# Moving six expert-tile steps in between the last two routers and the tile table

### What does this kernel compute?

```python
x = x + ga * attn_ref(layernorm(x) * (1 + ca) + sa)      # x: (4, 1024, 128)
h = layernorm(x) * (1 + cb) + sb
logits = h @ router_W + router_b                         # 8 experts
probs  = softmax(logits); top1 = argmax(probs)
gates  = one_hot(top1) * probs
hid    = relu(h @ W1[e] + b1[e])                         # 128 -> 512, for each expert e
y      = hid @ W2[e] + b2[e]                             # 512 -> 128
x = x + gb * sum_e gates[e] * y[e]
```

### What was edited?

On each of TensorE, VectorE and ScalarE the loop over the halves ends earlier, and what it did in its last rounds is written out, with the steps `early(1)` and on put between its pieces. TensorE does `early(1)` to `early(5)` before the last count, where before it did `early(0)` and `early(1)`; `early(1)` there now also waits for the last residual (`x1_d`). VectorE does `early(2)` to `early(5)` before `table_a` and `early(6)` between `table_a` and `table_b`; before, all of these stood behind `table_b`. ScalarE does `early(2)` to `early(4)` between the last routers' pieces. No operation is added or dropped, and the queues of SyncE and GpSimd are as they were.

VectorE:

```diff
-            for m in range(-1, HALVES + 2):
+            for m in range(-1, HALVES):
 
                 run_at(m - 1, bias2)
-                if m == HALVES:
-                    dve.wait_ge(S["ld_b"], 16)
-                    dve.wait_ge(S["b1_ok"], 1)
-                    early = early_steps(dve, tile_step)
-                    early(0)
-                    early(1)
...
                 run_at(m + 2, gelu_in)
+                if m == HALVES - 1:
+                    dve.wait_ge(S["ld_b"], 16)
+                    dve.wait_ge(S["b1_ok"], 1)
+                    early = early_steps(dve, tile_step)
+                    early(0)
+                    early(1)
                 router_at(m, router_a)
...
+            bias2(HALVES - 1)
+            early(2)
+            router_b(len(GROUPS) - 2)
+            place(len(GROUPS) - 2)
+            early(3)
+            router_a(len(GROUPS) - 1)
+            early(4)
+            router_b(len(GROUPS) - 1)
+            place(len(GROUPS) - 1)
+            early(5)
             table_a()
+            early(6)
             table_b()
-            for n in range(2, EARLY):
+            for n in range(7, EARLY):
                 early(n)
             late_steps(dve, tile_step)
```

TensorE:

```diff
-            for m in range(-1, HALVES + 1):
+            for m in range(-1, HALVES - 1):
...
-                if m == HALVES - 1:
-                    pe.wait_ge(S["ld_w1"], 16)
-                    pe.wait_ge(S["ld_w2"], 16)
-                    early(1)
                 run_at(m + 1, lambda u: sims(u, (1,)))
                 router_at(m, rank)
                 run_at(m + 1, lambda u: sims(u, (2, 3)))
-                if m == HALVES - 2:
-                    pe.wait_ge(S["rnb_d"], HALVES)
-                    early = early_steps(pe, tile_step)
-                    early(0)
+            pe.wait_ge(S["rnb_d"], HALVES)
+            early = early_steps(pe, tile_step)
+            early(0)
+            gated(HALVES - 1)
+            turn_xn2(HALVES - 2)
+            turn_h2(HALVES - 2)
+            pe.wait_ge(S["ld_w1"], 16)
+            pe.wait_ge(S["ld_w2"], 16)
+            pe.wait_ge(S["x1_d"], HALVES)
+            early(1)
+            router(len(GROUPS) - 2)
+            early(2)
+            rank(len(GROUPS) - 2)
+            turn_xn2(HALVES - 1)
+            early(3)
+            router(len(GROUPS) - 1)
+            turn_h2(HALVES - 1)
+            early(4)
+            rank(len(GROUPS) - 1)
+            early(5)
             pe.wait_ge(S["pl_d"], len(GROUPS))
             pe.wait_ge(S["hots_d"], len(GROUPS))
             pe.matmul(p_count, ones_h[:, :], hot_sum[:, :], start=True, stop=True).then_inc(S["cnt_d"], 1)
-            for n in range(2, EARLY):
+            for n in range(6, EARLY):
                 early(n)
             late_steps(pe, tile_step)
```

ScalarE:

```diff
-            for m in range(-1, HALVES + 3):
+            for m in range(-1, HALVES):
...
-                if m == HALVES + 1:
-                    early(1)
...
                 router_at(m - 1, router_exp)
+                run_at(m - 1, normed2)
                 if m == HALVES - 1:
                     act.wait_ge(S["ld_w1"], 16)
                     early = early_steps(act, tile_step)
                     early(0)
-                run_at(m - 1, normed2)
...
+            row_gates(HALVES - 3)
+            h2_rows(HALVES - 2)
+            early(1)
+            router_exp(len(GROUPS) - 2)
+            normed2(HALVES - 1)
+            early(2)
+            h2T_out(HALVES - 1)
+            early(3)
+            row_gates(HALVES - 2)
+            router_exp(len(GROUPS) - 1)
+            h2_rows(HALVES - 1)
+            early(4)
+            row_gates(HALVES - 1)
+            for n in range(5, EARLY):
                 early(n)
             late_steps(act, tile_step)
```

### Where does the old version spend its time?

The page is one execution under the profiler, slowest core; times in us unless marked ns, Lnnn a source line. Parts: engine busy times, 40 slices in busy tenths (PEclk is TensorE's granted clock), DMA queues, the critical chain, the costliest instruction groups (busy, mean ns, idle before and its releaser), DMA issues.

```text
span 220.1 us, 4724 instructions
## 1 busy us (share of the span) xinstructions
PE 174.8 (79%) x1193; PEld 145.3 (66%) x1194; DVE 157.0 (71%) x630; ACT 125.3 (57%) x286; POOL 110.2 (50%) x146
## 2 busy tenths in 40 slices
PE   0556797969985999877965697999898989999920
PEld 0555454647663776756544597899898989989810
DVE  3443469898998688898676388778686877868730
ACT  2246454878585945664376716566575765666510
POOL 7373023233469854885806774354355353544450
PEclk9999999999998879999799559999999999999985
DMA  5899950000021210313911478445344343544000
GB/s 149 241 344 322 325 189 3 1 1 1 3 84 60 108 41 0 144 47 123 296 46 64 153 283 284 137 124 132 119 131 131 100 134 108 144 109 127 25 2 0
DMA packets 18504, 26.61 MB, mean 121 GB/s; under 512 B 3082, under 2 KB 14128, under 8 KB 18488
## 3 DMA queue, kind: packets, MB, share of 16 engines
q1 hardware_dynamic: 14280, 17.94, 28.0%
q0 software_dynamic: 3296, 8.46, 10.6%
q10 hardware_dynamic: 912, 0.03, 0.2%
HBM read 14.99 MB, written 11.89 MB: 122 GB/s over the span
## 4 chain that ended last, share of the span: by engine, by line
PE 50%; issue 13%; DVE 12%; POOL 12%; ACT 5%; DMA 4%; POOLq 1%; SPq 0%; DVEq 0%; ACTq 0%
PE banks L1134 14%; PE banks L1142 14%; POOL expert_rows L471 7%; PE banks L1071 7%; PE banks L1025 2%; PE banks L1102 2%; PE banks L1125 2%; DMA tb<-expert_rows 2%; DVE st L669 2%; DMA wmod<-in_L_wmod 2%; ACT xn L527 2%; DVE rows L747 1%; POOL rows L459 1%; POOL rn L434 1%; PE banks L1086 1%
## 5 line engine op out<-in xcount | busy, mean ns | idle before, releaser
L501 POOL DMA_INDIRECT out_x<-ob,tok x39 | 38.3, 981 | 43.0 <-DVE ob L871 40.5
L1071 PE MATMUL banks<-outT 128*128 128x512 f32 (+3 forms) x96 | 43.2, 573 | 3.7 <-DVE mx L721 3.5
L1142 PE MATMUL banks<-w,hid 128*128 x312 | 42.8, 281 | 2.2 <-ACT hid L620 2.2
L1134 PE MATMUL banks<-h2s,w1s 128*128 128x128 f32 x312 | 42.9, 282 | 0.0
L620 ACT ACTIVATE hid<-hidb 128x512 f32<-128x512 f32 x39 | 24.6, 630 | 30.6 <-DVE hidb L859 30.5
L1142 PEld LDWEIGHTS banks<-w,hid 128*128 128x128 f32 x312 | 38.7, 195 | 2.9 <-issue 2.7
L1134 PEld LDWEIGHTS banks<-h2s,w1s 128*128 128x128 f32 x312 | 39.2, 197 | 0.4
L471 POOL DMA_INDIRECT expert_rows<-rows,pos x32 | 32.0, 999 | 10.4 <-issue 7.7
L859 DVE TENSOR_TENSOR hidb<-banks,b 128x512 f32<-128x512 f32 x39 | 27.0, 691 | 9.2 <-PE banks L1134 6.7
L721 DVE CUSTOM_DVE_ANT_0 scaled<-banks,rnb,rn 128x128 f32<-128x128 f32 (+7 forms) x32 | 25.8, 814 | 9.5 <-PE banks L1073 8.2
L1071 PEld LDWEIGHTS banks<-outT 128*128 128x128 f32 x96 | 18.0, 218 | 16.6 <-issue 11.1
(11 more groups left out here) (180 smaller groups left out, 285.3 us busy)
## 6 DMA issues: line engine op xcount, KB each, us to landing
tb<-expert_rows SPq DMA_DIRECT2D x39, 194.0 KB, 2.4
x_all<-in_L_attn_x SPq DMA_DIRECT2D x8, 256.0 KB, 6.4
w<-in_L_ffn_W SPq DMA_DIRECT2D x1, 2048.0 KB, 11.4
expert_rows<-pad_row SPq DMA_DIRECT2D x8, 194.0 KB
expert_rows<-pad_row SPq DMA_DIRECT2D x1, 1358.0 KB, 8.9
out_x<-ob,tok POOLq DMA_INDIRECT x39, 2.2
b<-in_L_ffn_b SPq DMA_DIRECT2D x1, 512.0 KB, 15.9
expert_rows<-rows,pos POOLq DMA_INDIRECT x32, 2.7
```

The lines of the kernel that those rows point to most:

```text
L501: pool.indirect_dma_start(out_rows, bass.IndirectOffsetOnAxis(ap=tok[slot][:, :], axis=0), ob[slot][:, :], None, bounds_check=last_row, oo ...
L1071: ins = pe.matmul(p_sim[t % 2][:, c:c + w], mine, outT[:, c:c + w], start=True, stop=not last)
L1134: ins = pe.matmul(p_hid[slot % 2][:, c * P:(c + 1) * P], w1s[slot % 2][:, c * P:(c + 1) * P], h2s[slot % 2][:, :], start=True, stop=True)
L1142: ins = pe.matmul(p_y[slot % 2], hid[slot % 2][:, c * P:(c + 1) * P], w2[:, bass.ds(expert(2) * (FC * D) + c * D, D)], start=(c == 0), sto ...
```

### How long did it take before?

| what | value |
|---|---|
| time, median of 3 runs | 223.84 us (222.02 to 225.22) |
| the profiled execution: its time, its span | 221.86 us, 220.1 us |
| granted TensorE clock, mean of the span | 0.938 of full speed |
| TensorE busy | 174.8 us (79%) |
| VectorE busy | 157.0 us (71%) |
| ScalarE busy | 125.3 us (57%) |
| GpSimd busy | 110.2 us (50%) |
| VectorE, one tile: bias (L859) | 691 ns mean |
| VectorE, one tile: result (L865, L871) | 291 and 292 ns mean |
| load of one tile from `expert_rows`, issue to landing | 2.4 us median |
| TensorE busy from 150 to 210 us | 9.2 to 10.0 of each 10 us |

### What did the forecast say?

Time is bounded by when TensorE's stream of tiles begins and whether it is fed: 5.5 us more from tile 6's landing to tile 8's turn plus about 2.5 us for the clock, about 8 us, gives 232 us (range 227.5 to 236).

### Faster or slower?

The kernel now needs 4.7% more time.

The changed kernel takes 233.87 us (median of 4 runs, 233.20 to 234.74) against 223.31 us for the kernel before timed beside it: a ratio of 1.047 (95% interval 1.038 to 1.056). It is slower, by about 10.6 us. The profiled execution took 233.80 us, with a span of 232.0 us; before it was 221.86 and 220.1 us, so the two spans differ by 11.9 us, somewhat more than the medians do.

A forecast was written before the change was run, and what follows sets the result against it.

The forecast's parts named there:

- Main cause: VectorE's step 6 between the table's halves: the second half can't start until tile 6 has landed; 5.5 us more.
- The rival: Steps ahead of the count delay padding stores, tile 6's landing and clock; 230 us or more with step 6 moved back.
- The sum from tile 6 to tile 8: From tile 6's landing to tile 8's turn, through W1, W2 and table: 9.95 us in place of 4.4.
- The clock: TensorE stands still twice for some microseconds and the clock falls to half behind that; about 2.5 us added.
- tile 6 at the same time: Padding addresses about 3 us later, given back by a load not waiting for tile 0; tile 6 lands near 139 us.
- The way to no loss: Inserted steps fill idle time without delaying the count; tile 6 lands at 135.2 us, 3.7 us earlier; about 225.6 us.

### Why was the prediction right, and which terms were mis-sized?

- **Main cause, as forecast.** VectorE's step 6 stands between the two halves of the tile table and needs W1 of tile 5, which TensorE does behind the turn of tile 6. So the second half of the table waits for tile 6 to land, and tile 8's load waits for the table. In the changed kernel the second half starts at 145.63 us though its inputs are ready at 131.87 us, and tile 8 is turned 12.10 us behind tile 6, against 4.36 us before. With that one step put back behind the table, tile 8 comes 5.46 us behind tile 6 and the kernel takes 223.6 us, a ratio of 1.008 (0.999 to 1.017) to the kernel before in place of 1.047 (1.038 to 1.056): of the 4.7% loss, some 3.9 points are this step. The traces say the same: from the last layer norm's statistics, ahead of which the edits change next to nothing, to the end they take 104.2 us before, 116.8 us changed and 108.3 us with the step put back. The rival, that the steps put ahead of the count are the main loss, wanted 230 us or more there.
- **The wait needs no step ahead of the count.** In the kernel before with only VectorE's steps 2 to 6 put between the halves, tile 8 came 10.70 us behind tile 6, and from the last statistics to the end it was 110.9 us against 104.2 us. That execution took 225.59 us against 221.65 us; the times of the others lie too far apart to size the loss by them.
- **The sum from tile 6 to tile 8, a little small.** Turn, W1, W2, finish, second half, reading the addresses and landing were put at 9.95 us, with a full clock. With TensorE kept busy by useless multiplications through most of its idle stretches the same distance was 10.63 us; the other 1.5 us of the 12.10 are the clock. All terms of this sum held within 0.2 us but one: from the end of the table to the load of tile 8 it took 1.44 us, in the changed kernel too, where 0.85 us, read from the addresses of the padding, had been put.
- **The clock, too small.** I added 2.5 us for it. With the idle stretches filled, 1.47 us fell away between tiles 6 and 8 and 1.97 us behind tile 8: 3.4 us. TensorE stood still for 12.10 and 6.64 us. The granted clock, 1.00 before the first of these stretches, was 0.50 (1.2 of 2.4 GHz) in 135 to 140 us, where not one matmul ran, and the first steps behind each stretch took nearly twice their time (W1 1.92 and 2.01 us, 1.06 otherwise). With useless work in the stretch it was 1.00 through 135 to 140 us. The Trainium skill says of this in "TensorE: Matmul & The Clock Gate", Part 1: "the default state is throttled, and activity releases the throttle". The trace agrees, with 0.50 when idle and 1.00 when kept busy.
- **The step that failed: tile 6 at the same time.** The prediction held that the padding addresses would come about 3 us later, and that tile 6's load would give this back since it no longer waits for tile 0. The first half measured 3.16 us (130.11 against 126.95). The second did not come: before, the padding stores left SyncE's queue at 132.78 us and the load went out at 133.84 us, so only 1.06 us could be won by no longer waiting. In the changed kernel the load went out right behind the stores, at 136.41 us, and tile 6 was turned at 141.06 us in place of 138.94: 2.1 us later, and 2.75 us later counted from the last statistics. With steps 4 and 5 of all three engines put behind the count as well as step 6 behind the table, the making of the addresses started 11.62 us behind the last statistics in place of 14.86 and tile 6 followed after 23.37 us, against 25.53 us with only step 6 put back. The kernel's time did not show this gain (226.0 against 223.6 us), so it rests on one trace each.
- **The way to no loss that the prediction named did not open.** It wanted the count not delayed and tile 6 landing 2.4 us behind the padding stores. The count came 2.9 us later behind the last statistics (13.55 us, 10.67 before). And the load of tile 6 took 4.61 us (5.05 before), not the 2.4 us of the median tile: it stands behind the padding stores and beside the last scattered rows, and the DMA engines were busy all the time then (a share of 1.01 in 135 to 140 us). That this traffic is what makes it longer was not tested.
- **Where the work moved ahead of the count went.** TensorE did four steps more ahead of the count, about 7.6 us of work, in what had been pauses between the routers, at the price of those 2.9 us. Taking them out of the work behind the count won nothing: tile 6 is turned some 12 us behind the count in both kernels (138.94 - 126.55, 141.06 - 128.80), and what before filled these 12 us was just those steps. "Perfetto Trace Analysis" of the Trainium skill, in its section "Optimization Strategy", names the interleaving of stages whose most contended engine differs as a thing that may help, and tells the reader to find what blocks each gap. Here the work was interleaved, but the gap that it came out of was set by a load, and it opened again as 12.10 us of idle time.

Every term was too small or nothing: 0 for tile 6's delay of 2.1 us, 9.95 us for 10.63, 2.5 us for the clock's 3.4. The forecast rise of 8 us against a measured 10.6 us shows this; that 232 us lies so near to 233.87 us is in part luck, as the forecast started from a median of 223.84 us and the kernel before took 223.31 us.

### What carries over to other kernels?

Before a step of a pipeline is put into the middle of a chain of small instructions, follow back everything that the step waits for, on the other engines too: if any of it stands behind a transfer, the chain's result now waits for that transfer, and what is loaded by that result waits twice. Work that fills a wait on a load is free where it stands; moved ahead, it only shows the wait. And look at the granted clock behind an idle stretch of TensorE: here the steps behind two such stretches ran at half the clock at first, which cost some 3.4 us in the trace.

### What was not expected of the hardware?

- One 128x512 f32 multiplication took 0.87 us (20.85 us for 24; the profile counts two records for each, 48), at a granted clock of 1.00. I had counted with about 0.45 us, the length of one record.
- The same first part of the program ended between 112.70 and 117.71 us in different executions. In the shortest the granted clock was 1.00 in every window up to 110 us; in the longest it was 0.91, 0.92 and 0.69 in 60 to 80, 80 to 100 and 100 to 110 us. But the changed kernel's execution had 1.00 there too, and ended at 115.25 us, so the clock is not all of it. Its 2.55 us over the shortest are there by 45 us already (the group of statistics that starts at 42.61 us in the shortest starts at 45.17 us), and the eight loads of `x` took 7.3 us there from issue to landing, as a median, against 6.5 us; whether the loads are the cause was not tried. A spread of 5 us is larger than most effects sought here.
